# Moments of x for all chunks formed ahead, their roots in two groups

### What does this kernel compute?

```python
x = x + _layernorm(_L0_attn_ref(_layernorm(x), ...))   # selective scan over 1024 steps, 256 channels x 16 states
x = x + _layernorm(_L0_ffn_ref(_layernorm(x), ...))    # argmax over 9 paths, each 128 -> 32 -> 128

def _layernorm(x, axis=-1, eps=1e-05):
    m = jnp.mean(x, axis=axis, keepdims=True)
    v = jnp.var(x, axis=axis, keepdims=True)
    return (x - m) / jnp.sqrt(v + eps)
# first thing in _L0_attn_ref, with eps = 1e-06:
    xn = x * jax.lax.rsqrt(jnp.mean(x * x, axis=-1, keepdims=True) + EPS) * g
```

### What does the change do?

Each chunk gets its own place for moments, roots and shifts. Chunks 2 to 7 are loaded a second time, in the head, into the buffers `x1` and `xf`, which nothing uses until later (three transfers of 512 KB, ahead of most constants). VectorE forms the moments of chunks 2 to 5 in the head and those of chunks 6 and 7 in step 0 at the start of units 2 and 4. POOL forms the roots of chunks 2 to 4 in the head and of chunks 5 to 7 in step 0 ahead of unit 8. The pieces after unit 3 are gone. The two constants that the diagonal matrices need have a semaphore of their own, so that they no longer wait for all constants.

```diff
+LATER_STATS = {(0, 2): 6, (0, 4): 7}
+LATER_GROUP = (0, 8)
...
-        mhalf = sb("mhalf", [128, 2, NT])
+        mhalf = sb("mhalf", [128, 6, NT])
...
+        xmv = sb("xmv", [128, CHUNKS, NT, 2])
+        xnm = sb("xnm", [128, CHUNKS, NT])
+        vv = sb("vv", [128, CHUNKS, 2, NT])
+        roots = sb("roots", [128, CHUNKS, 2, NT])
+        xnb = sb("xnb", [128, CHUNKS, NT])
...
# PLAN, after unit 3
-                ["a_stats"],
+                [],
...
-                ["a_rstd"],
+                [],
...
# HEAD
-            "dve": """a_stats@0 taps first_norm a_stats@1 winT:1 winT:2 x_copies negated sel out_copy diags first_dx:0 first_coef
+            "dve": """a_stats@0 taps first_norm a_stats@1 winT:1 winT:2 x_copies negated sel out_copy a_stats@2 a_stats@3
+                a_stats@4 diags a_stats@5 first_dx:0 first_coef
                 first_dx:1""",
-            "pool": "a_rstd@0 a_rstd@1 rem1@0 S@0",
+            "pool": "a_rstd@0 a_rstd@1 root_group:0 rem1@0 S@0",
...
-            const(dcol[:, :], col(D))
-            const(mk[:, :], mixk.rearrange("k d -> d k"))
+            const(dcol[:, :], col(D), "diag_loaded")
+            const(mk[:, :], mixk.rearrange("k d -> d k"), "diag_loaded")
+            for k, early in enumerate((x1[:, 0:2], x1[:, 2:4], xf[:, 0:2])):
+                sp_.dma_start(early, xv[2 + 2 * k:4 + 2 * k].rearrange("n p i d -> p n i d"))\
+                    .then_inc(s[f"xw_loaded{k}"], 16)
...
+            def root_group(k):
+
+                three = slice(2 + 3 * k, 5 + 3 * k)
+                wait(pool, "a_mv", 4 + 3 * k)
+                nc.gpsimd.tensor_scalar(xnm[:, three, :], xmv[:, three, :, 0], -1.0, None, ALU.mult)
+                nc.gpsimd.tensor_scalar(vv[:, three, 0, :], xmv[:, three, :, 1], 1.0 + EPS_RMS, EPS_LN * EPS_RMS,
+                                        ALU.mult, ALU.add)
+                nc.gpsimd.tensor_scalar(vv[:, three, 1, :], xmv[:, three, :, 1], EPS_LN, None, ALU.add)\
+                    .then_inc(s["a_group"], 1)
+                pool.wait_ge(s["a_group"], 2 * k + 1)
+                flat = lambda v: v[:, three].rearrange("p n a b -> p (n a) b")
+                nc.gpsimd.tensor_tensor(flat(roots), flat(vv), mhalf[:, :, :], ALU.pow).then_inc(s["a_group"], 1)
+                pool.wait_ge(s["a_group"], 2 * k + 2)
+                nc.gpsimd.tensor_tensor(xnb[:, three, :], xnm[:, three, :], roots[:, three, 0, :], ALU.mult)\
+                    .then_inc(s["a_rstd"], 9)
...
# POOL, unit
+                if (n, u) == LATER_GROUP:
+                    root_group(1)
...
             def a_stats(n, par):
-                dve.wait_ge(s[f"xa_loaded{par}"], loads(n, par))
-                wait(dve, "a_rstd", n - 1)
-                stats(n, xa[:, par], 0, "a_stats", "a_mv")
+                wait(dve, "a_mv", n - 1)
+                if n < 2:
+                    dve.wait_ge(s[f"xa_loaded{par}"], 16)
+                    src = xa[:, par]
+                else:
+                    dve.wait_ge(s[f"xw_loaded{n // 2 - 1}"], 16)
+                    src = x1[:, n - 2] if n < 6 else xf[:, n - 6]
+                stats(n, src, 0, "a_stats", "a_mv", xmv[:, n])
...
             def diags():
-                dve.wait_ge(s["consts_loaded"], 16 * N_CONST)
+                dve.wait_ge(s["diag_loaded"], 16 * N_DIAG)
...
# VectorE, unit
+                if (n, u) in LATER_STATS:
+                    a_stats(LATER_STATS[n, u], 0)
```

More of the change, by code:

```diff
@@ L105, in build @@
         xa = sb("xa", [128, 2, NT, DM])
-        vv = sb("vv", [128, 2, NT])
-        roots = sb("roots", [128, 4, 2, NT])
+        xmv = sb("xmv", [128, CHUNKS, NT, 2])
[3 more added lines that the diff above has]
+        xnb = sb("xnb", [128, CHUNKS, NT])
         xr = sb("xr", [128, NT, DM])
@@ L173, in build @@
         w_banks = [psum(f"w_ps{i}", [128, T]) for i in range(W_BANKS)]
-        names = """front_loaded consts_loaded win_loaded xa_loaded0 xa_loaded1 xres_loaded0 xres_loaded1 ob_free
+        names = """front_loaded diag_loaded consts_loaded win_loaded xa_loaded0 xa_loaded1 xw_loaded0 xw_loaded1 xw_loaded2 xres_loaded0 xres_loaded1 ob_free
             ident_ready sel_ready pool_const taps_ready wT_done wT_copied0 wT_copied1 wx_copied out_copied first_xr aexp_ready vec_const
-            a_stats a_mv a_rstd a_xr a_tr a_xT a_zx a_zxc a_silu a_zs a_wx a_coef a_hi a_rem1 a_mid a_S a_ld a_dt a_dx diag_ready
+            a_stats a_mv a_group a_rstd a_xr a_tr a_xT a_zx a_zxc a_silu a_zs a_wx a_coef a_hi a_rem1 a_mid a_S a_ld a_dt a_dx diag_ready
             b_ready bu_ready decay_ready c_stored c_loaded0 c_loaded1 c_loaded2 c_loaded3 scanned carry_kept prod_ready y_added y_skip yg_ready
@@ L462, in build @@
         N_FRONT = 7
-        N_CONST = 8 + 2 * PG + 1 + PATHS
+        N_DIAG = 2
+        N_CONST = 6 + 2 * PG + 1 + PATHS
         @block.sync
@@ L470, in _ @@
             col = lambda v: v.rearrange("(h p) -> p h", p=128)
-            count = {"front_loaded": 0, "consts_loaded": 0}
+            count = {"front_loaded": 0, "diag_loaded": 0, "consts_loaded": 0}
             def const(dst, src, name="consts_loaded"):
@@ L503, in _ @@
                     const(b1c[PR * p:PR * p + PH, j:j + 1], b1[PG * j + p].rearrange("(m a) -> m a", a=1))
-            assert count == {"front_loaded": N_FRONT, "consts_loaded": N_CONST}, count
+            assert count == {"front_loaded": N_FRONT, "diag_loaded": N_DIAG, "consts_loaded": N_CONST}, count
             def load_xa(n, par):
@@ L578, in a_rstd @@
                 wait(pool, "a_mv", n)
[L579 to L585, removed]
+                nc.gpsimd.tensor_scalar(xnm[:, n, :], xmv[:, n, :, 0], -1.0, None, ALU.mult)
@@ L586, in a_rstd @@
+                nc.gpsimd.tensor_scalar(vv[:, n, 0, :], xmv[:, n, :, 1], 1.0 + EPS_RMS, EPS_LN * EPS_RMS, ALU.mult, ALU.add)
+                nc.gpsimd.tensor_scalar(vv[:, n, 1, :], xmv[:, n, :, 1], EPS_LN, None, ALU.add).then_inc(s["a_rstd"], 1)
                 wait(pool, "a_rstd", n, 1)
-                nc.gpsimd.tensor_tensor(roots[:, n % 4], vv[:, :, :], mhalf[:, :, :], ALU.pow).then_inc(s["a_rstd"], 1)
+                nc.gpsimd.tensor_tensor(roots[:, n], vv[:, n, :, :], mhalf[:, 0:2, :], ALU.pow).then_inc(s["a_rstd"], 1)
@@ L588, in a_rstd @@
                 wait(pool, "a_rstd", n, 2)
-                nc.gpsimd.tensor_tensor(nb[:, 0, :], nm[:, 0, :], roots[:, n % 4, 0, :], ALU.mult).then_inc(s["a_rstd"], 1)
+                nc.gpsimd.tensor_tensor(xnb[:, n, :], xnm[:, n, :], roots[:, n, 0, :], ALU.mult).then_inc(s["a_rstd"], 1)
+            def root_group(k):
[12 more added lines that the diff above has]
+                    .then_inc(s["a_rstd"], 9)
@@ L679, in t_root @@
                 return piece_
-            run_all("pool", unit, pieces, {}, {"r1": t_root(1, "t_rr", "t_r1"), "r2": t_root(2, "t_x1", "t_r2"),
+            run_all("pool", unit, pieces, {"root_group": root_group}, {"r1": t_root(1, "t_rr", "t_r1"), "r2": t_root(2, "t_x1", "t_r2"),
                                            "r3": t_root(3, "t_z", "t_r3"), "r4": t_root(4, "t_g", "t_r4")})
@@ L699, in first_norm @@
                 for t in range(2):
-                    last = nc.scalar.activation(xr[:, t, :], xa[:, 0, t, :], ACT.Identity, bias=nb[:, 0, t:t + 1],
+                    last = nc.scalar.activation(xr[:, t, :], xa[:, 0, t, :], ACT.Identity, bias=xnb[:, 0, t:t + 1],
                                                 scale=roots[:, 0, 0, t:t + 1])
@@ L709, in norm @@
             def norm(dst, src, i, name, root=None):
-                root = rs[:, i, :] if root is None else root
+                root, shift = root or (rs[:, i, :], nb[:, i, :])
                 for t in range(NT):
-                    last = nc.scalar.activation(dst[:, t, :], src[:, t, :], ACT.Identity, bias=nb[:, i, t:t + 1],
+                    last = nc.scalar.activation(dst[:, t, :], src[:, t, :], ACT.Identity, bias=shift[:, t:t + 1],
                                                 scale=root[:, t:t + 1])
@@ L717, in a_norm @@
                 wait(act, "a_rstd", n)
+                act.wait_ge(s[f"xa_loaded{par}"], 8 * (n - par) + 16)
                 wait(act, "a_tr", n - 1)
-                norm(xr, xa[:, par], 0, "a_xr", roots[:, n % 4, 0, :])
+                if n == 1:
+                    act.wait_ge(s["first_xr"], 1)
+                norm(xr, xa[:, par], 0, "a_xr", (roots[:, n, 0, :], xnb[:, n, :]))
             def c1_xs(n, par):
@@ L725, in c1_xs @@
                 for t in range(NT):
-                    last = nc.scalar.activation(rr[:, t, :], xres[:, par, t, :], ACT.Copy, scale=roots[:, n % 4, 1, t:t + 1])
+                    last = nc.scalar.activation(rr[:, t, :], xres[:, par, t, :], ACT.Copy, scale=roots[:, n, 1, t:t + 1])
                 last.then_inc(s["c1_xs"], 1)
@@ L991, in first_norm @@
                 for t in range(2, NT):
-                    last = nc.vector.tensor_scalar(xr[:, t, :], xa[:, 0, t, :], roots[:, 0, 0, t:t + 1], nb[:, 0, t:t + 1],
```

(13 more changed lines are left out.)

### What did one profiled run look like?

The page is one execution under the profiler, slowest core; times in us unless marked ns, Lnnn a source line. Parts: engine busy times, 40 slices in busy tenths (PEclk is TensorE's granted clock), DMA queues, the critical chain, the costliest instruction groups (busy, mean ns, idle before and its releaser), DMA issues.

```text
span 577.3 us, 6605 instructions
## 1 busy us (share of the span) xinstructions
PE 498.5 (86%) x1555; PEld 240.1 (42%) x1555; DVE 546.2 (95%) x1004; ACT 381.3 (66%) x727; POOL 462.0 (80%) x382
## 2 busy tenths in 40 slices
PE   4889679867887999889997999989997998888892
PEld 3334224323343445354443545344444544344661
DVE  6599999999999999989999999999999999999686
ACT  2987863768458755947677856957677756561573
POOL 6177886798688968799798998899898997978543
PEclk9989999999999999979999999989997999799997
DMA  4251332123222321112221231222222221100001
GB/s 99 55 192 48 107 114 69 42 76 110 74 73 75 105 79 69 41 74 75 74 91 59 72 113 40 79 68 87 74 91 75 76 90 68 60 1 0 20 19 38
DMA packets 27591, 41.45 MB, mean 72 GB/s; under 512 B 5718, under 2 KB 19232, under 8 KB 27552
## 3 DMA queue, kind: packets, MB, share of 16 engines
q1 hardware_dynamic: 26752, 40.75, 21.3%
q10 hardware_dynamic: 800, 0.27, 0.2%
HBM read 38.65 MB, written 2.36 MB: 71 GB/s over the span
## 4 chain that ended last, share of the span: by engine, by line
PE 36%; DVE 22%; issue 20%; ACT 12%; POOL 8%; DMA 1%; DVEq 0%; ACTq 0%; POOLq 0%
PE y_ps L1484 14%; DVE h L1134 12%; PE w_ps L1351 5%; DVE bu_ps L1125 5%; ACT decay L864 4%; POOL prod L661 3%; PE w_ps L1465 3%; PE w_ps L1416 2%; POOL hm L648 2%; PE w_ps L1437 2%; PE b_ps L1475 2%; DVE st L1039 1%; PE w_ps L1393 1%; PE y_ps L1409 1%; ACT xr L712 1%
## 5 line engine op out<-in xcount | busy, mean ns | idle before, releaser
L661 POOL TENSOR_TENSOR prod<-h,csb 128x1024 f32<-128x1024 f32 x128 | 301.1, 2359 | 51.0 <-issue 24.2
L1484 PE MATMUL y_ps<-prod,ident 128*128 128x512 f32 x512 | 248.5, 611 | 2.0 <-DVE yg L1070 1.1
L864 ACT ACTIVATE decay<-dt,nega 128x512 f32<-128x512 f32 x256 | 169.0, 714 | 3.9 <-DVE h L1134 3.7
L1484 PEld LDWEIGHTS y_ps<-prod,ident 128*128 128x128 f32 x512 | 100.7, 197 | 89.8 <-issue 82.7
L1125 DVE TENSOR_TENSOR bu_ps<-b_ps,dx 128x512 f32<-128x512 f32 x128 | 86.6, 677 | 2.8 <-PE b_ps L1475 2.2
L1125 DVE TENSOR_TENSOR b_ps<-b_ps,dx 128x512 f32<-128x512 f32 x128 | 88.1, 689 | 0.0
L1134 DVE TENSOR_TENSOR_SCAN h<-decay,carry,bu_ps 128x512 f32<-128x512 f32 x64 | 81.4, 1272 | 0.0
L1134 DVE TENSOR_TENSOR_SCAN h<-decay,carry,b_ps 128x512 f32<-128x512 f32 x64 | 80.3, 1255 | 0.0
L1134 DVE TENSOR_TENSOR_SCAN h<-decay,bu_ps 128x512 f32<-128x512 f32 x64 | 77.5, 1210 | 0.1
L1475 PE MATMUL b_ps<-S,sel 99*128 99x512 bf16 x126 | 50.1, 398 | 30.5 <-DVE h L1134 28.9
L1134 DVE TENSOR_TENSOR_SCAN h<-decay,b_ps 128x512 f32<-128x512 f32 x64 | 76.4, 1194 | 0.0
(11 more groups left out here) (222 smaller groups left out, 673.2 us busy)
## 6 DMA issues: line engine op xcount, KB each, us to landing
csb<-c_rows SPq DMA_DIRECT2D x64, 512.0 KB, 3.6
xa<-in_L_attn_x_dram SPq DMA_DIRECT2D x8, 256.0 KB, 4.9
xres<-in_L_attn_x_dram SPq DMA_DIRECT2D x8, 256.0 KB, 4.7
out_dram<-ob SPq DMA_DIRECT2D x6, 256.0 KB, 2.5
out_dram<-ob SPq DMA_DIRECT2D x4, 128.0 KB, 1.8
win_n<-in_L_attn_W_in_dram ACTq DMA_DIRECT2D x1, 256.0 KB, 4.2
c_rows<-coef SPq DMA_DIRECT2D x8, 32.0 KB, 1.6
w<-in_L_ffn_W_dram SPq DMA_DIRECT2D x3, 48.0 KB
```

What stands on the lines that cost most here:

```text
L661: nc.gpsimd.tensor_tensor(prod[:, u % RING, :, :], h[:, u % RING, :, :], cbc, ALU.mult)\
L864: nc.scalar.activation(decay[:, place, i, :], dt[:, par, i, :], ACT.Exp, scale=nega[:, i, u:u + 1]).then_inc(s["decay_ready"], 1)
L1484: last = nc.tensor.matmul(y_ps[i][:, :], ident[:, :], prod[:, u % RING, i, :], start=(u == 0), stop=(u == NS - 1))
```

### What were the times without the change?

| | before |
|---|---|
| time, median of 3 | 579.89 us |
| profiled execution | 579.02 us, span 577.3 us |
| VectorE (DVE) busy | 546.2 us, 95% |
| TensorE (PE) busy | 498.5 us, 86% |
| POOL busy | 462.0 us, 80% |
| ScalarE (ACT) busy | 381.3 us, 66% |
| moments of x, L1039, 32 instructions | 6.8 us, mean 276 ns |
| roots of x, POOL L587, 128x8 | 8 of mean 1799 ns |
| other roots, POOL L615, 128x4 | 26 of mean 1036 ns |
| load of x for one chunk | 256 KB, 4.9 us from issue to landing |

### Faster or slower?

Change in run time: -0.22%.

The changed kernel takes 578.28 us (median of 16 runs) against 579.04 us of the kernel before in the same sessions (16 runs). The ratio is 0.9978, 95% interval 0.9968 to 0.9988: faster by 0.2%, about 1.3 us by the ratio and 0.8 us by the two medians, where 4.0 us were forecast. The profiled execution took 578.04 us, its span is 1.0 us shorter than before (576.3 against 577.3).

The account below looks back on a forecast made before the run. VectorE was taken as the bound once the scans run: six moments pieces removed, 7.1 us, less 2.4 returned in step 0, less 0.7 for waits in steps 3 to 5, gives 4.0 us, so 575.9 us, range 574.5 to 578.7.

Parts of the forecast that it names:

- the sum that led to 575.9: Whole kernel: 7.1 us less 2.4 gives 4.7 us on VectorE; 0.7 us taken off leaves 4.0 us gained.
- the claim that VectorE bounds the kernel wherever the scans run: Once the scans run, whatever leaves VectorE's queue shortens the step, until a wait for TensorE takes its place.
- the term forecast at 0.7 us: Steps 3 to 5: 0.7 us taken off the gain, as part of the saving becomes waiting for TensorE's results.
- the price read from the queue: One moments piece in VectorE's queue costs 1.18 us, from its start at 38.53 to the next product at 39.71.
- the 1.18 forecast: Step 0: one moments piece removed at 1.18 us, two come back for chunks 6 and 7 at 2.4 us.
- the 4 to 5 estimated: POOL's roots for 24 columns: 4 to 5 us, by the rate of 1.66 us for 8 columns.
- The head: Before the scans: four pieces, 4.7 us, fit 6.2 us of VectorE's holes; no growth if x lands by about 15 us.

### Why was the prediction wrong?

The direction was right and the size was not: 4.0 us were forecast, the ratio gives 1.3 us. The measured 578.28 us lies in the stated range (574.5 to 578.7 us) by its width and not by the sum that led to 575.9.

**The step that failed** is the claim that VectorE bounds the kernel wherever the scans run, and that only 0.7 us of the saving would be lost to waits in steps 3 to 5. It was read from busy shares, 59.09 of 61.00 us in step 3. Measured from gate to gate (the gate is VectorE's `yg`, after unit 2 of each step), steps 3, 4 and 5 went from 67.00, 65.01 and 65.04 us to 66.87, 64.99 and 64.89: 0.30 us instead of 3 x 1.18 us. So the term forecast at 0.7 us measured 3.2 us. That saved time turns into waiting was foreseen in kind; its size was taken off without a working. In steps 3 and 4 of the kernel before VectorE already waited, 0.89 and 0.86 us, ahead of its sum of the paths' output (`z`, 40 to 42 us after the gate), so work taken out ahead of that wait could not move it; in step 5 it did not wait there, but the same chain ended only 0.2 us before VectorE came to it.

**The main cause.** In these steps the stretch from the gate to the sum `z` (40.01 us in step 4 before, 39.99 after) is held by a chain outside VectorE, which ends later than VectorE's own work there or, in step 5 of the kernel before, 0.2 us ahead of it: TensorE's queue to the convolution, ScalarE's order to the normalisation, POOL's residual sum and masked values, TensorE's paths' sum. The moments stood behind unit 3, beside this chain, so VectorE without them only reached its next wait sooner, in step 4 a wait of 1.16 us for POOL's residual sum, where it had not waited before. It shows in two runs. With the moments and roots of chunks 5 to 7 put back there, the three steps lasted 67.09, 65.00 and 65.02 us, no more than 0.22 us longer than without them, at the same granted clock, and the kernel took 575.73 us, 2.5 us less than the changed one. The same eight instructions placed behind `z` lengthened that stretch by 1.17 us a step (25.00 to 26.17), and the kernel took 581.02 us, 2.7 us more than the changed one; the whole steps grew by 0.00, 0.74 and 2.27 us, because the stretches ahead of `z` differ as well between the two profiles, by 0.43 to 1.16 us and in both directions. In its own stretch a microsecond of VectorE's work was free on one side of `z` and cost its full price on the other, with VectorE 97 to 99% busy in these steps of the kernel before.

**TensorE's clock is part of that chain.** The paths' sum runs in two groups of matmuls, and in steps 3, 4 and 5 the second came 6.39, 5.07 and 5.07 us after the first in the kernel before and 6.25, 5.06 and 5.06 us in the changed one, with a mean granted clock of 0.61 to 0.75 from the first group to `z`. Where the clock stayed at 1.00 there it took 3.38 us (steps 3 and 4 of the kernel before with one of ScalarE's pieces moved). So 1.7 to 3.0 us of the chain is low clock. An estimate from these rows: at full clock the chain of the kernel before would end 39.0, 38.3 and 38.2 us after the gate, while VectorE's work up to `z` took 40.05, 38.84 and 40.05 us where nothing held it up (the kernel with the piece moved). VectorE would then have set the pace in all three steps of the kernel before, and with 1.18 us less work in each about 2.8 of the 3.5 us would have counted. One step agrees: with less work on TensorE (one of three taps of the mix, a quarter of the skip product), step 3 of the changed kernel kept the clock at 1.00 and was 1.17 us shorter than step 3 of the kernel before with the same part left out. No run had both kernels at full clock throughout.

Moving that piece of ScalarE, the normalisation of chunk n+2, two units later and so out of the chain made the kernel before 3.6 us faster (575.35 us), but its profile also had the full clock in steps 3 to 5, and the two are not separated. The changed kernel with the same move took 575.34 us, no less, with TensorE at a low clock in steps 3 to 6 of its profile, and that pair settles nothing.

**What held.** Steps 1 and 2, where the paths' sum does not run yet, got 1.18 and 1.17 us shorter, the price read from the queue. In step 0 the two moments pieces added for one removed cost 0.96 us, near the 1.18 forecast; since steps 4 and 5 gave next to nothing back for chunks 6 and 7, this was the change's net loss. POOL's roots of three chunks at once, a power of 24 columns, took 4.19 us, within the 4 to 5 estimated; in step 0 VectorE did not wait for them.

**The head** was forecast not to grow. In the pair of profiles the first scan starts at 26.52 us, against 25.83 before, which looks like 0.7 us lost. The runs do not show it to be the change's: in three traces with the head of before it starts at 25.83, 25.98 and 26.44 us, in four with the changed head at 26.52, 25.95, 25.95 and 26.06. The time goes with TensorE's first convolutions, 7.80 us in the changed kernel's profile and 7.11 us in the three other traces with its head.

So step 0 plus 0.96, steps 1 and 2 minus 2.35 and steps 3 to 5 minus 0.30 give minus 1.7 us, within the interval of the ratio (0.7 to 1.9 us faster); with the head's 0.7 it is the 1.0 us by which the two profiled spans differ.

The Trainium skill (Perfetto Trace Analysis, Identifying the Most-Contended Engine) says that the engine with the highest occupancy is the most contended and should be optimised first. In steps 1 and 2 this trace agrees; in steps 3 to 5 the measurement differs, since 1.0 us less of VectorE's work a step shortened them by 0.1 us. The same page (Optimization Strategy) says that the most-contended engine can change between regimes and has one look at the gaps on it within a regime, and who ends them: VectorE's gaps of 0.89 and 0.86 us ahead of `z` in steps 3 and 4 of the kernel before were that sign; step 5 had no gap there.

### What carries over to other kernels?

Cut a pipelined step at the instructions where the busiest engine waits, even if it waits for under 1 us, and time each stretch by itself: work saved ahead of such a wait only lengthens it, work saved behind it shortens its stretch in full. Where the engine does not wait, see how long before it the other chain ends: in step 5 here it was 0.2 us, and that was all there was to gain. An engine that is 97% busy can have nothing to give in three fifths of a step (40 of 65 us). Before moving work out of the steady state, ask for each piece which side of the wait it is on, and do not pay on a bounding stretch (here 0.96 us in step 0) for work that was free where it stood.

### What was not expected of the hardware?

TensorE's granted clock decides part of each step. In the changed kernel and in the kernel before it fell, in every step from 3 to 6, from 1.00 to 0.50, from 2.4 to 1.2 GHz, close to where TensorE starts the paths' sum after its idle wait for POOL, 3.35 us in step 4 of both. But such a wait alone does not settle it: in step 3 of the changed kernel with less work on TensorE (one of three taps of the mix, a quarter of the skip product) it waited 3.26 us at the same place and the clock stayed at 1.00. With ScalarE's normalisation moved two units later, the kernel before kept the clock in step 4 after a wait of 1.78 us, the changed one lost it after 2.89 us, and four matmuls that take 1.88 us at full clock took 3.56. In the kernel before with less work on TensorE it fell in step 3 after a wait of only 2.30 us. The Trainium skill (TensorE: Matmul & The Clock Gate, What's actually happening) describes a gate between these two clocks that follows how busy TensorE has been; the trace agrees with the two levels and with a fall close to an idle wait. What made the clock fall in one run and not in the other was not settled here.
